# Decoder kernel: the second causal attention's norms, projection and splits moved into its neighbours' loops, norms' roots on GpSimd, experts summed into x, last batch stored by tile

## The chip, the cores and the metric

One core of one Trainium2 chip. The metric is the device time of one execution in microseconds (us). The engines are named as in the profile: PE (TensorE matmul), PEld (its weight loads), DVE (VectorE), ACT (ScalarE), POOL (GpSimd), SP (SyncE, which here only issues DMAs).

## What is computed

Two batches of 512 tokens of width 128 go through two decoder layers. `ln` is a layer norm without weights, `ln1` and `ln2` have weights.

```python
x = x + attn(ln(x))                      # causal, 16 heads of 8, rms norm and rope on q and k
x = x + xattn(ln(x), ctx, ctx, mask)     # 16 heads of 64, 154 context rows, masked
y = ln(x)                                # the "ffn" of layer 0 is a block of its own:
y = y + attention(ln1(y))                #   second causal attention, 16 heads of 8
y = y + moe(ln2(y))                      #   8 experts, top 2, exact gelu
x = x + y
x = x + divergence_attention(ln(x))
x = x + cross_attention_1(ln(x), ctx)
h = ln(x)                                # layer 1's experts: 8 of 512 hidden, top 2, silu
x = x + h + sum_e(gate_e * (silu(h @ we1_e + be1_e) @ we2_e + be2_e))
```

## The kernel before

Every engine has one instruction list, written out by hand; engines meet only in semaphores. The stages follow each other in all lists with the number s that the code gives them: causal attention (s = 0), cross-attention (1) of batch 0 and then of batch 1, causal attention (2), experts (3), divergence attention (4), cross-attention of layer 1 (5), experts (6). A batch is four tiles of 128 tokens. The eight PSUM banks are `bank[0..7]`.

**Layer norm.** DVE's `layer_norm` computes mean and variance (`bn_stats`, `bn_aggr`), writes `ln_var` and signals `log_in`. ACT's `layer_norm`, at a fixed place of ACT's list, computes `exp(-0.5 ln(var))` and signals `log_out`. DVE waits for that, makes one Newton step (`inverse_root`, four small instructions), and writes the four normed tiles. `next_input(s, b)` calls it; for s = 2 it is called twice in a row, x to y and y to z with the weight `ln1_w`.

**Cross-attention, `cross_attention(b)`.** After the queries, PE, DVE, ACT and POOL run a loop of 32 steps, one for a pair of heads and a tile: PE `scores(i)` into banks 0 to 3, DVE `maxima(i)`, ACT `exps(i)`, DVE `invert`, POOL the scaling by the inverse sum, PE `transposes(i - 4)` into banks 4, 5 and 6, copies of them (ACT `copy_pT`, DVE `copy_rT`), PE `values` into bank 7 every four steps, DVE `copy_oT`. Then PE multiplies by Wo and DVE adds bias and result to x (`x_added`). POOL has its 64 steps for both batches in one list, and after them `prepare(2)`.

**Second causal attention, `causal_attention(2)`.** Before its main loop: both batches of x are normed twice, PE turns z (`turn_z`), ACT copies it (`copy_zT`), PE projects to q, k and v (`project_qkv`), ACT and DVE copy these out of PSUM (`copy_qkv`, the head of DVE's `prepare`). Then q and k of batch 0 are split into three bf16 parts by ACT (`first_parts`, `second_parts`) and DVE (`prepare`), those of batch 1 by POOL (`prepare`). PE waits for DVE's `parts_ready`. `keep_busy(n, o)` issues n matmuls whose result nobody reads. A lead of LEAD = 14 maxima follows, then 16 groups g of two heads: `scores(g, c)` for c = 0, 1, 2 on PE, `exps(g, c)` on ACT, eight maxima on DVE, which run 14 ahead, and `values` of four heads in every second group, from g = 2 on. PE's `raw_scores` for maximum n waits for maximum n - 3, since the raw scores rotate through three banks.

**Experts, `experts(s)`.** For each batch and expert, PE `hidden(g)`, ACT gelu or silu, PE `down(g)`, DVE adds gate times result to `total`, which is y (s = 3) or z (s = 6). After a batch's eighth expert DVE adds for s = 6 the bias from bank 1, and then adds `total` to x. SP stores each batch with one DMA.

## Time and profile before

| | us |
|---|---|
| median of 3 runs | 656.66 (656.51 to 656.91) |
| profiled execution, its own time | 657.23 |
| span of that execution in the trace | 655.4 |
| mean granted PE clock | 0.989 |
| PE busy | 591.2 |
| ACT / DVE / POOL busy | 367.6 / 348.4 / 101.4 |

Times in the rows are microseconds from the start of the span, at the end of a row often nanoseconds. In a row of the timeline the first number is the start, the second the length (of all of the xN together), then the engine, the line of the kernel, the operation, output <- inputs and the shape; in brackets stands how long the engine had been idle and what ended that. In a row of busy time by stretches there stand the stretch, its length, the busy us (and instructions) of PE, PEld, DVE, ACT and POOL, the granted PE clock as a share of 2.4 GHz (PEclk), the share of the DMA engines and GB/s.

### The profile page before, as it was taken

To read this page: it belongs to the slowest core of one execution; us is meant where nothing else is said; L and a number is where in the kernel's file an instruction comes from. 1 tells how busy PE (TensorE), PEld (TensorE's weight loads), DVE (VectorE), ACT (ScalarE), POOL (GpSimd) and SP (SyncE) were. 2 spreads that over 40 slices of the span, in tenths; PEclk is the share of its full clock that TensorE was granted. 3 is DMA by queue.
4 is the path that set the end of the run, shared out by engine and by line. 5 is a ranking of instruction groups with operands and counts; after the bars stand their busy time and mean duration, and the time that the engine had idled before them with its cause. 6 is when DMAs were issued, how large, how long until landed. Compare 5 with 4: busy or idle time off the path is not lost. (4 is left out here: it accounts for less than half of the span.)

```text
span 655.4 us, 12368 instructions
## 1 busy us (share of the span) xinstructions
PE 591.2 (90%) x4342; PEld 350.1 (53%) x4359; DVE 348.4 (53%) x1579; ACT 367.6 (56%) x894; POOL 101.4 (15%) x195
## 2 busy tenths in 40 slices
PE   8888988889989999988889798999998899999996
PEld 4534444434446444644444444677656657776775
DVE  6677776646641465567777675655525261312112
ACT  3767786748761777123887683535292464434331
POOL 3276000006540455008000000000000000000000
PEclk9998999999999999999999999999999889999999
DMA  8500000000000000070000000000000000000000
GB/s 231 185 1 2 2 1 3 1 1 0 2 1 0 2 1 1 1 252 6 1 2 2 1 2 1 0 1 1 1 0 1 1 0 1 1 0 17 1 1 17
DMA packets 9550, 12.30 MB, mean 19 GB/s; under 512 B 2312, under 2 KB 7056, under 8 KB 9232
## 3 DMA queue, kind: packets, MB, share of 16 engines
q1 hardware_dynamic: 9488, 11.50, 5.8%
q8 instruction: 35, 0.57, 0.3%
q14 instruction: 27, 0.22, 0.1%
HBM read 10.97 MB, written 0.52 MB: 18 GB/s over the span
## 5 line engine op out<-in xcount | busy, mean ns | idle before, releaser
L1368 DVE CUSTOM_DVE_ANT_0 rest<-bank,con 128x128 bf16<-128x128 f32 (+3 forms) x256 | 112.5, 487 | 46.4 <-PE bank L402 41.7
L896 ACT ACTIVATE pT<-bank 128x512 f32<-128x512 f32 (+1 forms) x192 | 91.5, 534 | 20.5 <-PE bank L420 20.4
L1003 ACT ACTIVATE wide<-bank,cols 128x512 f32<-128x512 f32 x64 | 43.5, 687 | 49.0 <-PE bank L635 48.9
L285 PE MATMUL bank<-halves,ident_bf 128*128 128x512 bf16 x238 | 60.7, 389 | 4.6 <-ACT v L847 1.5
L1514 DVE SCALAR_TENSOR_TENSOR z<-bank,gate,z 128x128 f32<-128x128 f32 x64 | 18.0, 344 | 85.9 <-PE bank L645 85.9
L645 PEld LDWEIGHTS bank<-values_x,wide 128*128 128x128 f32 x512 | 59.5, 192 | 7.2 <-issue 6.9
L952 ACT ACTIVATE pT<-pT,xneg 128x154 f32<-128x154 f32 x128 | 53.0, 416 | 14.4 <-DVE xneg L1419 11.6
L645 PE MATMUL bank<-values_x,wide 128*128 128x128 f32 x512 | 59.6, 275 | 0.0
L635 PE MATMUL bank<-zT,early 128*128 128x512 f32 x128 | 57.9, 595 | 0.0
L402 PE MATMUL bank<-qkT 64*128 64x128 bf16 (+3 forms) x256 | 53.5, 303 | 4.4 <-DVE top L1368 0.7
L1419 DVE CUSTOM_DVE_ANT_0 pT<-bank,mask 128x154 f32<-128x154 f32 x128 | 35.1, 312 | 41.8 <-PE bank L545 41.8
L885 ACT COPY qkT<-bank 128x1024 bf16<-128x1024 bf16 x32 | 32.4, 1012 | 23.9 <-PE bank L377 22.5
L438 PE MATMUL bank<-pT,v 128*9 128x128 f32 (+3 forms) x512 | 42.3, 434 | 3.6 <-DVE x L1267 1.2
L413 PE MATMUL bank<-qmT,qkT 64*128 64x512 bf16 (+3 forms) x256 | 40.6, 304 | 1.8 <-ACT pT L896 1.7
L1193 POOL TENSOR_TENSOR o_quad<-pT,xrs 128x52 f32<-128x52 f32 x64 | 17.4, 273 | 149.4 <-DVE xrs L1427 149.3
L285 PEld LDWEIGHTS bank<-halves,ident_bf 128*128 128x128 bf16 x255 | 23.5, 100 | 30.5 <-issue 9.2
L545 PE MATMUL bank<-kTx,wide 64*128 64x154 f32 x256 | 38.5, 337 | 1.4 <-ACT wide L941 1.4
L1196 POOL TENSOR_TENSOR pT<-pT,xrs 128x256 f32<-128x256 f32 x64 | 39.2, 613 | 0.0
L545 PEld LDWEIGHTS bank<-kTx,wide 64*128 64x128 f32 x256 | 23.6, 185 | 27.0 <-DVE xneg L1419 13.9
L635 PEld LDWEIGHTS bank<-zT,early 128*128 128x128 f32 x128 | 23.2, 190 | 23.7 <-issue 23.4
L645 PEld LDWEIGHTS bank<-w_l,wide 128*128 128x128 f32 x256 | 30.9, 192 | 8.0 <-issue 6.7
L420 PE MATMUL bank<-halves 64*128 64x128 bf16 x512 | 34.2, 218 | 0.0
(259 smaller groups left out, 987.9 us busy)
## 6 DMA issues: line engine op xcount, KB each, us to landing
early<-in_we SPq DMA_DIRECT2D x1, 2048.0 KB, 8.7
w_l<-in_w SPq DMA_DIRECT2D x1, 1024.0 KB, 6.5
x<-in_x SPq DMA_DIRECT2D x2, 256.0 KB, 4.0
early<-in_xWk SPq DMA_DIRECT2D x1, 512.0 KB, 6.4
early<-in_xWv SPq DMA_DIRECT2D x1, 512.0 KB, 7.5
early<-in_xWq SPq DMA_DIRECT2D x1, 512.0 KB, 7.0
early<-in_xWo SPq DMA_DIRECT2D x1, 512.0 KB, 6.0
out_x<-x SPq DMA_DIRECT2D x2, 256.0 KB, 2.3
```

The source lines that it names most:

```text
L285: mm(o[:], ident_bf[:], halves[:].rearrange("p a n -> p (a n)"), start=True, stop=True)
L402: mm(bank[1 + (n_item + hh) % 3][:, 0:(t + 1) * P], qkT[r, g % 4, t * P:t * P + P], qkT[r, g % 4, TOK:TOK + (t + 1) * P], start=True, stop ...
L413: mm(bank[4 + m % 3][:, at:at + (NT - j) * P], qkT[r, g % 4, TOK + j * P:TOK + j * P + P], qmT[r, g % 2, j * P:TOK], start=True, stop=False)
L438: last = mm(bank[7][32 * i:32 * i + VW, j * P:TOK], v9[:, b, j, 4 * k + i, :], pT[:, g % 3, i % 2, PT_AT[j]:PT_AT[j] + w], start=(j == 0), ...
L545: last = mm(bank[2 * (g % 2) + hh][:, 0:CTX], qTx[r, c, t * P:t * P + P], kTx[r, b, c, :], start=True, stop=True)
L635: mm(bank[2 + m % 4][:], w1[n][:, f * P:f * P + P], zT[:, b, :], start=True, stop=True).then_inc(S("h_full"), 1)
L645: last = mm(bank[6 + g % 2][:, t * P:t * P + P], hT[:, (g * fc + c) % 8, t * P:t * P + P], w2[n][:, e * fc + c, :], start=(c == 0), stop=( ...
L896: af(pT[:, g % 3, hh, at:at + w], bank[4 + m % 3][:, 0:w], ACT.Exp)\
L952: last = af(xp[:, g % 4, hh, 0:CTX], xs[:, g % 2, hh, :], ACT.Exp, bias=xneg[:, g % 2, hh:hh + 1], scale=-1.0, accum_out=xsum[:, g % 4, hh ...
L1003: ins = af(hT[:, m % 8, :], bank[2 + m % 4][:], ACT.Silu, bias=be1[:, f:f + 1])
L1196: nc.gpsimd.tensor_tensor(p, p, xrs[:, g % 4, :].unsqueeze(2).to_broadcast([P, 2, P]), ALU.mult)\
L1368: v.tensor_tensor_reduce(s_scr[:, i % 2, 0:w], bank[1 + n_item % 3][:, 0:w], causal[:, TOK - w:TOK], 1.0, LOWEST, ALU.add, ALU.max, top[:, ...
```

## The change

- `next_input(2, 0)` (both norms of batch 0) goes behind cross-attention of batch 0. Inside the loop of batch 1's cross-attention: PE turns z after step 1 and projects after step 3, ACT copies at the same steps and does the first parts at steps 9 and 12 and the second parts at 15 and 18; DVE takes its heads at step 3 (`take_heads`), subtracts at 11 and 14 (`take_rest`), repeats the first parts at 16 (`repeat_first`), and does the third parts at 18 and 21 (`take_third`). PE's `transposes(0)` now waits for these copies, because the projection uses banks 4 to 7. Six `keep_busy` matmuls of that loop go.
- Batch 1: its two norms are cut into `norm_begin` and `norm_end` and laid among DVE's maxima (begin before the first, end and second begin behind maxima 7 and 9, end behind 15). PE turns and projects it in groups 0 and 1 of the main loop through bank 7 (`late_rows`, `late_heads`), ACT copies it there (`copy_late`). PE's first `values` waits for `v_copied` of both batches. The `keep_busy` of 8, 20, 2 and 32 ahead of the attention go.
- The root of every norm from s = 2 on is one POOL instruction, a power of -0.5 on 128x4 (`roots`); ACT's `layer_norm` calls go, and with them two table loads in experts (3). POOL does the roots of batch 0 after 32 of its 64 cross-attention steps, those of batch 1 ahead of its `prepare(2)`.
- Experts add into x; y or z is added to x for both batches ahead of the first expert, and the bias of experts (6) at each batch's seventh.
- The last expert of the last batch writes each token tile into a PSUM bank of its own (`tail_bank`), DVE adds tile by tile, and SP stores batch 1 with four DMAs of one tile each.

The core of the diff (semaphores, declarations, renamed indices left out):

```diff
@@ SP
-            for b in range(NB):
-                sp.wait_ge(x_added, 12 + b + 1)
-                sp.dma_start(out_v[:, tiles(b), :], x[:, tiles(b), :]).then_inc(x_stored, 16)
+            sp.wait_ge(x_added, 13)
+            sp.dma_start(out_v[:, tiles(0), :], x[:, tiles(0), :]).then_inc(x_stored, 16)
+            for t in range(NT):
+                sp.wait_ge(tile_done, t + 1)
+                sp.dma_start(out_v[:, NT + t, :], x[:, NT + t, :]).then_inc(x_stored, 16)
@@ PE, causal_attention
-                if s == 2:
-                    pe.wait_ge(x_added, 2 * s - 1)
-                    keep_busy(8, bank[4])
-                    pe.wait_ge(x_added, 2 * s)
-                for b in range(NB):
-                    turn_z(s, b, z_bank[b])
-                    if s == 2:
-                        keep_busy(20 if b == 0 else 2, bank[5])
-                    project_qkv(s, b)
+                if s == 0:
+                    for b in range(NB):
+                        turn_z(s, b, z_bank[s, b])
+                        project_qkv(s, b)
...
-                keep_busy(12 if s == 0 else 32, bank[4])
...
+                def late_rows():
+                    pe.wait_ge(x_added, 2 * s)
+                    turn_z(s, 1, z_bank[s, 1])
+                def late_heads(part):
+                    if part == 0:
+                        loaded(pe, "att2")
+                        pe.wait_ge(zT_ready, zt_index(s, 1) + 1)
+                    else:
+                        pe.wait_ge(S("qk1_copied"), 2 * part)
+                    for t in range(NT) if part == 2 else (2 * part, 2 * part + 1):
+                        cols_t = slice(2 * P, 3 * P) if part == 2 else slice(0, 2 * P)
+                        w = P if part == 2 else 2 * P
+                        at = t * P if part == 2 else t % 2 * w
+                        last = mm(bank[7][:, at:at + w], zT[:, 1, t * P:t * P + P], w_qkv[n][:, cols_t],
+                                  start=True, stop=True)
+                    last.then_inc(S("late_full"), 1)
@@ PE, main loop: behind raw_scores(at), raw_scores(at + 2), raw_scores(at + 4)
+                    if s == 2 and g == 1:
+                        late_heads(0)
...
+                    if s == 2 and g == 1:
+                        late_heads(1)
...
+                    if s == 2 and g == 0:
+                        late_rows()
+                    if s == 2 and g == 1:
+                        late_heads(2)
@@ PE, cross_attention
+                    if b and i == 0:
+                        pe.wait_ge(sem("a2_v_ready"), 1)
+                        pe.wait_ge(sem("a2_v_copied"), 1)
                     pe.wait_ge(S("p_normed"), g + 1)
...
+                    if b and i == 1:
+                        turn_z(2, 0, z_bank[2, 0])
+                    if b and i == 3:
+                        project_qkv(2, 0)
-                    if i in (1, 2, 3, 8):
+                    if i == 8 or i in (1, 2, 3) and b == 0:
                         keep_busy(4 if i == 8 else 2, bank[7])
@@ POOL
+            def roots(first, count):
+                for n in range(first, first + count):
+                    pool.wait_ge(root_in, n + 1)
+                    nc.gpsimd.tensor_tensor(ln_r0[:], ln_var[:], ln_pow[:], ALU.pow).then_inc(root_out, 1)
             for g in range(NB * XC * NT):
+                if g == XC * NT:
+                    roots(0, 2)
...
+            roots(2, 2)
             prepare(2)
+            roots(4, 4 * NB)
@@ DVE, causal_attention
-                prepare(s)
+                if s == 0:
+                    prepare(s)
+                else:
+                    norm_begin(1, x, True)
...
                 for n_item in range(LEAD):
                     maximum(n_item)
+                    if s == 2 and n_item == 7:
+                        norm_end(1, x, y, True)
+                    if s == 2 and n_item == 9:
+                        norm_begin(1, y, True)
...
                         maximum(n_item)
+                        if s == 2 and n_item == 15:
+                            norm_end(1, y, z, True, ln1_w, z_ready)
@@ DVE, cross_attention
+                    if b and i == 3:
+                        take_heads(2)
+                    if b and i in (11, 14):
+                        take_rest(2, (i - 11) // 3)
+                    if b and i == 16:
+                        repeat_first()
+                    if b and i in (18, 21):
+                        take_third(2, (i - 18) // 3)
                     c, r = divmod(i - 12, NT)
                     if r == 0 and 0 <= c < XC:
                         copy_oT(c)
@@ DVE, experts
+                for b in range(NB):
+                    add_residual(b)
                 for g in range(NB * E):
...
-                        dst = total[:, NT * b + t, :]
+                        dst = x[:, NT * b + t, :]
+                        o = tail_bank[t] if last else bank[6 + g % 2]
...
+                    if s == 6 and e == BIAS_STEP + 1:
+                        add_bias(b)
...
-                    if s == 6:
-                        dve.wait_ge(S("be2_full"), b + 1)
-                        link(v.tensor_tensor(tb, tb, bank[1][:].rearrange("p (t c) -> p t c", t=NT), ALU.add))
-                    v.tensor_tensor(xb, xb, tb, ALU.add).then_inc(x_added, 1)
+                    dve.sem_inc(x_added, 1)
```

## Rows read from the trace of the kernel before

**Rows 1.** The page's first part: busy us, share of the span, instructions.
```profile
PE 591.2 (90%) x4342; PEld 350.1 (53%) x4359; DVE 348.4 (53%) x1579; ACT 367.6 (56%) x894; POOL 101.4 (15%) x195
```

**Rows 2.** Busy time in two stretches: batch 1's cross-attention loop, main loop of attention 2.
```profile
217.10:266.70 49.60, 45.58 (x274) 23.26 (x276) 28.16 (x173) 35.51 (x143) 26.90 (x64) 1.00 0.01 1
311.10:396.10 85.00, 72.57 (x924) 36.66 (x924) 61.16 (x283) 66.73 (x130) 0.00 (x0) 1.00 0.01 2
```

**Rows 3.** Timeline from the end of cross-attention to attention 2's main loop.
```profile
271.37 7.41 PE L602 MATMUL bank<-early,wide 128*128 128x128 f32 x64
271.95 0.87 DVE L1225 BATCH_NORM_STATS2 ln_stats<-x 128x6 f32<-128x128 f32 x4
273.95 0.16 DVE L1217 TENSOR_TENSOR ln_t<-ln_r 128x4 f32<-128x4 f32 x1 [0.51 <-ACT ln_r L805]
279.84 0.69 DVE L1240 TENSOR_TENSOR z<-z,rows 128x512 f32<-128x512 f32 x1
287.60 2.85 PE L335 MATMUL bank<-w_qkv,zT 128*128 128x384 f32 x8 [1.45 <-ACT zT L809]
291.01 0.49 DVE L1260 COPY v<-bank 128x128 f32<-128x128 f32 x2
303.25 0.62 PE L377 MATMUL bank<-ident_bf,slots 128*128 128x128 bf16 x8 [0.48 <-DVE slots L1339]
305.24 0.29 DVE L1368 CUSTOM_DVE_ANT_0 rest<-bank,con 128x128 bf16<-128x128 f32 x1 [2.05 <-PE bank L402]
311.13 0.55 PE L413 MATMUL bank<-qmT,qkT 64*128 64x512 bf16 x2
```

**Rows 4.** Timeline: first maximum and first transposes of batch 1's cross-attention.
```profile
217.79 0.32 DVE L1419 CUSTOM_DVE_ANT_0 pT<-bank,mask 128x154 f32<-128x154 f32 x1 [9.06 <-PE bank L545]
220.87 0.44 PE L561 MATMUL bank<-con,pT 128*128 128x128 f32 x2
```

**Rows 5.** Timeline of the same loop in its steady part.
```profile
231.85 0.41 PE L561 MATMUL bank<-con,pT 128*128 128x128 f32 x2 [0.48 <-DVE pT L1434]
232.35 0.67 DVE L1439 COPY wide<-bank 128x512 f32<-128x512 f32 x1
233.24 1.08 PE L576 MATMUL bank<-pT,values_x 128*64 128x512 f32 x4
```

**Rows 6.** Timeline: DVE's three copies of the first parts, in attention 0 and 2.
```profile
28.03 0.82 DVE L1339 COPY slots<-slots 128x1024 bf16<-128x1024 bf16 x3
297.31 2.49 DVE L1339 COPY slots<-slots 128x1024 bf16<-128x1024 bf16 x3
```

**Rows 7.** Busy time of one group (g = 1) of attention 2's main loop.
```profile
316.40:321.70 5.30, 3.73 (x46) 1.99 (x45) 4.38 (x21) 4.76 (x10) 0.00 (x0) 1.00 0.00 0
```

**Rows 8.** Busy time in stretches where the PE clock fell (PEclk, third from the end).
```profile
58.00:60.00 2.00, 1.26 (x18) 0.85 (x18) 1.93 (x6) 1.70 (x5) 1.92 (x4) 1.00 0.00 0
60.00:62.00 2.00, 0.99 (x12) 0.73 (x12) 1.81 (x7) 0.78 (x2) 0.91 (x1) 0.71 0.00 0
467.90:529.00 61.10, 54.45 (x283) 35.33 (x285) 28.40 (x138) 27.20 (x86) 0.00 (x0) 0.92 0.00 1
```

**Rows 9.** Timeline: where ACT's norm roots stand in the way.
```profile
396.91 0.20 ACT L804 ACTIVATE ln_log<-ln_var 128x4 f32<-128x4 f32 x1 [0.39 <-DVE ln_var L1230]
...
505.79 0.17 DVE L1217 TENSOR_TENSOR ln_t<-ln_r 128x4 f32<-128x4 f32 x1 [1.04 <-ACT ln_r L805]
```

**Rows 10.** Groups by line: ACT's exps, two POOL tensor_tensor (xcount | busy us, mean ns).
```profile
L952 ACT ACTIVATE pT<-pT,xneg 128x154 f32<-128x154 f32 x128 | 53.0, 416 | 14.4 <-DVE xneg L1419 11.6
...
L1196 POOL TENSOR_TENSOR pT<-pT,xrs 128x256 f32<-128x256 f32 x64 | 39.2, 613 | 0.0
...
L1175 POOL TENSOR_TENSOR rope_c<-con,qk_w 128x32 f32<-128x32 f32 x2 | 0.5, 251 | 0.1
```

**Rows 11.** Timeline: the end of the span.
```profile
650.12 1.13 DVE L1514 SCALAR_TENSOR_TENSOR z<-bank,gate,z 128x128 f32<-128x128 f32 x4 [2.45 <-PE bank L645]
652.72 0.39 SPq L274 DMA_DIRECT2D out_x<-x  x1
```

More of the change, by code:

```diff
@@ L867, in causal_attention, with second_part @@
+            def second_part(s, i):
+                dst, at = ((qs_b[0], 3 * HD), (ks_b[0], HD))[i]
+                act.wait_ge(sem(f"a{s}_rest1"), i + 1)
+                nc.scalar.copy(dst[:, :, at:at + HD], rest_b[:, 0, i]).then_inc(sem(f"a{s}_part2"), 1)
             def causal_attention(s):
                 S = lambda name: sem(f"a{s}_{name}")
[L869 to L873 removed]
@@ L918, in causal_attention @@
                     exps(g, 0)
+                    if s == 2 and g == 1:
+                        copy_late(0)
                     if s == 0 and g < 2:
@@ L1220, in inverse_root, with norm_begin @@
                 link(v.tensor_tensor(r, r0, tmp, ALU.mult))
-            def layer_norm(b, src, dst, weight=None, done=None):
-                norms[0] += 1
+            def norm_begin(b, src, by_pool):
                 for t in range(NT):
@@ L1229, in layer_norm, with norm_end @@
                 link(ins)
-                v.tensor_scalar(ln_var[:], ln_mv[:, :, 1], EPS_LN, None, ALU.add).then_inc(log_in, 1)
-                dve.wait_ge(log_out, norms[0])
-                dve.wait_ge(log_in, norms[0])
+                ins = v.tensor_scalar(ln_var[:], ln_mv[:, :, 1], EPS_LN, None, ALU.add)
+                if by_pool:
+                    roots[0] += 1
+                    ins.then_inc(root_in, 1)
+                else:
+                    norms[0] += 1
+                    ins.then_inc(log_in, 1)
+            def norm_end(b, src, dst, by_pool, weight=None, done=None):
+                if by_pool:
+                    dve.wait_ge(root_out, roots[0])
+                    dve.wait_ge(root_in, roots[0])
+                else:
+                    dve.wait_ge(log_out, norms[0])
+                    dve.wait_ge(log_in, norms[0])
                 inverse_root(ln_r[:], ln_r0[:], ln_var[:], ln_t[:])
@@ L1244, in layer_norm @@
                     ins.then_inc(done, 1)
+            def layer_norm(b, src, dst, weight=None, done=None, by_pool=False):
+                norm_begin(b, src, by_pool)
+                norm_end(b, src, dst, by_pool, weight, done)
             def next_input(s, b):
```

210 lines of the change are left out of this document (129 added, 81 removed).

## The prediction, made before the changed kernel was run

> **What bounds the kernel now.** I read the page's first part, then the chain that ended last, then busy time by stretches, then the timeline at each place that the diff touches. PE is busy 591 us of 655 [rows 1], but a part of that is `keep_busy`, so its share says little where other engines are the slow ones. In batch 1's cross-attention loop PE is busy 45.6 of 49.6 us, ACT 35.5, DVE 28.2, POOL 26.9 [rows 2]: PE sets the pace, and work put there on DVE or ACT is free only as long as it makes PE wait for nothing. In the main loop of attention 2 it is 72.6, 66.7 and 61.2 of 85 [rows 2]: all three are near the bound and hand work around, so little fits in without cost. Between the two lies a stretch in which PE does almost nothing useful: the last product of cross-attention ends at 278.78 (271.37 + 7.41), and the first transposes of the split q and k start at 303.25, when DVE's last copy is done; the main loop starts at 311.13 [rows 3]. This gap of 24.47 us is what the main part of the change is after. The other parts are short serial pieces on DVE, ACT and SP.
>
> **Part by part.** The sum is made against the profiled execution's own 657.23 us (span 655.4, 1.8 around it); the median of the runs is 656.66, 0.57 lower, which is taken off at the end.
>
> *A. The gap goes: -24.5.* `turn_qk(0)` waits for the v copies and `parts_ready`, all done in the loop by then, and not for `x_added`. It starts as the last product ends.
>
> *B. Batch 0's part, now ahead of and in the cross-attention loop: +6.2.* The two norms took 8.58 us on DVE (271.95 to 280.53) [rows 3]. They now stand where DVE idles 9.06 us before its first maximum [rows 4]; this hides them, unless POOL's root is over 0.2 us dearer than ACT's (below). If that cover were gone they would cost their excess. At step 3 PE projects. ACT's copy of z follows its exps of steps 0 and 1, which start 0.6 behind the first maximum (217.79) [rows 4] and take two instructions of 0.42 each [rows 10], 1.7 for both; the copy is done at about 220.7, so the projection of 2.85 us ends at 223.55. DVE's v copies ended 1.05 us behind the projection before (291.50 against 290.45) [rows 3]; so `transposes(0)` runs at about 224.65, not 220.87 [rows 4]: +3.8. Queued behind this wait on PE are `scores(5)` and all that follows; ACT, DVE and POOL wait for those. Nothing gives it back, since PE sets the pace. The six `keep_busy` that go stood in idle time and are worth nothing.
> Later DVE pieces count only where PE waits for DVE soon after. `take_rest(0)` at step 11 (0.65) stands right before `copy_rT`, for which the transposes already wait 0.48 us [rows 5]: +0.6. `repeat_first` at step 16 stands ahead of `copy_oT`, which ends at 233.02 for `values` at 233.24 [rows 5], a margin of 0.2. Its three copies took 0.82 us together in attention 0, where POOL was idle, and 2.49 in attention 2, where POOL was casting [rows 6]. These are the bounds; in the loop POOL is busy about half of the time [rows 2], so I take 1.7, less the margin, plus what the next step loses: +1.6. `take_rest` at 14 and `take_third` at 18 and 21 (about 1.2 each) stand where DVE idles over 1 us: +0.2. ACT's four pieces of 0.6 us spread over ten steps are hidden by its 14 idle us of 49.6 [rows 2]. The sum is 6.2, with bounds 4.9 and 8.5.
> The Trainium skill (SBUF: State Buffer, Who interferes with whom) says that DVE copies in a two-port mode and GpSimd lock each other out for whole instructions. The pair of rows agrees, 0.82 against 2.49 [rows 6]; by that rule alone the three copies would cost 2.3 here, and the sum would be 0.7 longer.
>
> *C. Batch 1's part, in the lead and groups 0 and 1: +8.5.* In the lead DVE is the bound, PE's `raw_scores` being tied to maxima three back. First +3.8 there, in three steps. DVE begins with its addition to x and the first half of a norm, 2.3 us, where its first maximum came 1.99 us after `turn_qk(0)` (305.24 against 303.25) [rows 3]: +0.35. `norm_end` behind maximum 7 is four small instructions and the tiles, 1.95 us from 273.95 on; `norm_begin` behind 9 is 1.5 (271.95 to 273.44) [rows 3]. PE's `scores(0, 0)` stands behind raw score 13, which waits for maximum 10, behind all three: 0.35 + 1.95 + 1.5 = 3.8. Then, in group 0, `norm_end` with the weight behind 15 is 2.65, of which DVE's idle time in group 0 (0.9 of 5.3 as in rows 7) takes some: +1.9; raw score 19 waits there and with it `late_rows`. In group 1 PE gets 2.9 us more (the 2.85 of the projection [rows 3], in three pieces) and ACT 2.1 (three copies), but each copy follows its piece, and each next piece its copy; ACT has 0.5 us free in a group [rows 7]. Own work alone gives 1.6, strict alternation with PE 3.5: +2.8. POOL's split of batch 1 starts some 15 us into the attention, takes 14, and is wanted only for group 8, 40 us later: 0. The removed `keep_busy` of the gap are in A. Bounds 6 and 10.
>
> *D. PE clock: +1.* In attention 0 the granted clock fell from 2.4 to 1.2 GHz within 60 to 62, after PE had been busy 1.26 of 2 us and then 0.99 of 2 [rows 8]. In the new lead PE idles more than that: of the 3.3 us around maxima 8 to 10 it works about 0.8. I expect a fall there. Group 0 is DVE's, which hides most of it; bounds 0 and 4.
> The Trainium skill (TensorE: Matmul & The Clock Gate, Part 1) says that the array runs throttled by default and that only sustained activity releases it. It speaks against taking out 62 `keep_busy` matmuls and for this fall; by row and rule the term is the same one.
>
> *E. Roots on POOL.* ACT's root costs DVE 0.51 us [rows 3]. Before this trace no power op is seen. POOL's small tensor_tensor takes 0.25 [rows 10], with two semaphore hops of 0.05 to 0.08 it is 0.35 from below; from above, one of 128x256 takes 0.61 [rows 10], so 0.75. A power costs more than a product: I take 0.6. It is on the path behind attention 2, experts (3) and the divergence attention: +0.3 for three. In (5, 1) DVE waited 1.04, since ACT's root stood behind `queries(0)` [rows 9]; now 0.6: -0.4. In group 15 ACT idled 0.39 and then did two instructions of 0.2 ahead of its last exps [rows 9], on the chain: -0.6. The two table loads that go lie where PE is busy without a gap: 0. The norms ahead of experts (6) are covered by 12 `keep_busy`: 0.
>
> *F. Experts.* The final addition to x, one DVE instruction of the shape of line 1240 (0.69 [rows 3]), leaves the chain behind experts (3): -0.7. The two put ahead of the experts add 1.4 us to DVE before its first accumulation, which PE needs only at `down(2)`, 6 us later: 0. If that cover were gone it would be 1.4 in each of the two.
>
> *G. End: -2.2.* The last accumulation began at 650.12, the store was issued at 652.72 [rows 11]. Now the last tile's own instruction is a quarter of the four (0.34) and the store follows at 650.5. Its transfer, 64 KB for 256, I leave as it is, 2.7 to the span's end; it can only be shorter, by up to 0.5. SP's other stores (0.39 each [rows 11]) fit between tiles 0.9 us apart. The load of the experts' weights waits for `x_added` 4, which comes 6 us later and is wanted 240 us later: 0.
>
> Sum: -24.5 + 6.2 + 8.5 + 1.0 + 0.3 - 0.4 - 0.6 - 0.7 - 2.2 = -12.4. 657.23 - 12.4 = 644.8, and less 0.57: **644.3** as a median.
>
> **Rivals.**
> 1. *The inserts cost more.* The DVE and POOL locks take their upper bounds (B at 8.5), the alternation in group 1 too (C at 10), and PE stays at half clock through group 1 (D at 4). All together add 6.8: 651; any two, 648 to 650. For it: rows 6 and 8. Against it: POOL is idle in the lead, and DVE covers the slow PE.
> 2. *PE keeps its clock.* In the stretch from 467.9 to 529 PEclk is 0.92 [rows 8], that is 9.8 us of 61.1 at 1.2 GHz (twice 0.08 of it), at its end, ahead of experts (6). The stages ahead become 0.4 us tighter. If the fall doesn't come, half of the 9.8 goes, less some 0.9 where DVE's norm is next: 4 us; and with no fall in the lead another 1: 639.
> 3. *Slower than before: the power on POOL is dear.* Each us over 0.6 costs three times on the path, twice for batch 0 ahead of cross-attention, once in (5, 1), and from 3 us on in the lead too. The gain of 12.4 is gone when a root takes about 2.7 us; at 3 us the time is 659. For it: nothing in the trace prices a power. Against it: it is four numbers a partition.
> 4. *The gap's gain is not had*, because PE's first `turn_qk` still waits for a late split: the last piece is at step 21 of 32, 15 us before, so this needs a gross misreading; it would give 655 to 658.
>
> **How the numbers follow.** Forecast (642 to 647.5): 0.56. Rival 1: 0.18. Rival 2: 0.19. Rival 3: 0.04. Rival 4: 0.03, evenly spread over the three signs. Range 638.5 to 650: it holds the forecast, rival 2 and most of rival 1. A difference under 0.2% (1.3 us) can't be told from none here. Faster: 0.56 + 0.18 + 0.19 + 0.01 = 0.94; same 0.01; slower 0.05.
>
> **What would show it.** Right: `turn_qk(0)` at about 285 (B gives +6.2 on 278.8), with PE's `transposes(0)` of batch 1 near 224.7; the main loop's first scores at 296.6, 11.7 behind it; group 2 some 15.3 behind that (twice 5.3, and 4.7); root to root 0.6 us; the store issued right behind a 0.34 us instruction. Wrong: a PE wait at step 17 over 3 us, PEclk under 1.00 for more than one stretch of the loop, a POOL instruction over 1 us at each norm, or `transposes(0)` waiting for ACT rather than DVE. It would be wrong most easily through C, where three engines wait in a ring and I added waits by hand.

## The result and the profile after: faster, by less than half of what was forecast

| | before | changed |
|---|---|---|
| median | 657.1 us (18 runs, 654.04 to 660.87) | 651.36 us (18 runs, 648.09 to 656.9) |
| ratio to before | | 0.9928, 95% interval 0.9900 to 0.9957 |
| profiled execution, its own time | 657.23 us | 650.46 us |
| its span | 655.4 us | 648.7 us |
| mean granted PE clock in it | 0.989 | 0.976 |

The kernel became 0.7% faster by the ratio (4.7 us on 656.7; the medians lie 5.7 apart), where 644.3 was forecast, 12.4 less than before. The range, from 638.5 to 650, does not hold the median. Most of the miss is in one stretch, groups 2 to 15 of attention 2. Executions over 1.5% above the fastest of their kernel are left out of the ratios: none of these two kernels, but in the experiments one of six of the quarters (653.28 us), two of six of the halves (654.9) and one of six of fill (651.89), with which those ratios would be 0.983, 0.984 and 0.986.

The page of the changed kernel, busy time (answers to [rows 1]) and the granted clock in 40 slices:

```profile
PE 582.6 (90%) x4284; PEld 346.2 (53%) x4299; DVE 348.4 (54%) x1579; ACT 359.8 (55%) x861; POOL 113.9 (18%) x208
...
PEclk9998998999999999996989799999999989999999
```

DVE is busy for the same 348.4 us; POOL has 12.5 more, 12.1 of it the twelve powers (below). Beside dips that before had too (near 60 us and ahead of experts (6)) the clock shows new ones, the deepest in attention 2, from 292 to 373 us. With half clock for (1 - 0.976) x 2 x 648.7 = 31 us against 14 before, PE spent 17 us more at 1.2 GHz.

The timeline of the changed kernel at the places that answer to [rows 3, 4]: the projection inside the cross-attention loop, `transposes(0)`, the first turn of q and k, the first scores, and a later group:

```profile
223.07 2.85 PE L342 MATMUL bank<-w_qkv,zT 128*128 128x384 f32 x8 [1.23 <-ACT zT L850]
...
227.02 0.44 PE L595 MATMUL bank<-con,pT 128*128 128x128 f32 x2 [0.64 <-DVE v L1350]
...
286.58 0.61 PE L398 MATMUL bank<-ident_bf,slots 128*128 128x128 bf16 x8
...
297.35 0.92 PE L434 MATMUL bank<-qmT,qkT 64*128 64x512 bf16 x2
...
323.30 0.40 PE L409 MATMUL bank<-ident_bf,slots 128*128 128x128 bf16 x4 [2.05 <-DVE slots L1489]
```

The gap is gone: `turn_qk(0)` starts at 286.58, with no idle time before it, for 303.25. The stages ahead, which the change does not touch, were 1.7 us later already in this execution (the addition of batch 0's cross-attention to x is at 209.73 for 208.04; a clock fall in attention 0, at 99 to 103, is one that before did not have), so the inserts in the loop cost 286.74 - 278.78 - 1.7 = 6.3 at the end of the last product. Scores (0, 0) come 10.77 behind `turn_qk(0)`, for 7.88. Group 2 begins at 312.62, 15.27 behind them, for 10.57. Up to here the kernel is 9.1 us ahead of before, 10.8 without what attention 0 had lost. The last product of `values`, however, ends at 396.90 for 400.27, only 3.4 ahead. This is where the gain went.

Busy time of the changed kernel in this main loop, by stretches (it answers to the second row of [rows 2]; columns as there):

```profile
297.30:320.70 23.40, 20.78 (x199) 11.98 (x201) 16.97 (x72) 16.36 (x33) 10.27 (x15) 0.79 0.19 52
320.70:328.40 7.70, 5.53 (x54) 2.50 (x52) 6.57 (x23) 4.56 (x9) 2.41 (x3) 0.78 0.01 3
328.40:362.80 34.40, 29.91 (x382) 15.89 (x380) 24.77 (x116) 27.05 (x52) 0.00 (x0) 0.99 0.01 2
362.80:396.90 34.10, 29.96 (x358) 13.64 (x360) 20.32 (x96) 22.34 (x45) 1.01 (x1) 0.91 0.01 2
```

The second row is one group, which took 5.3 us before [rows 7] and takes 7.7 here, at a clock of 0.78 and with POOL busy 2.4 us where it was idle. What POOL does to it is seen when its timeline is laid beside DVE's. POOL and DVE in the changed kernel:

```profile
320.93 1.15 POOL L1225 TENSOR_TENSOR wide<-rest,wide 128x512 bf16<-128x512 f32 x1
322.04 1.15 POOL L1226 TENSOR_TENSOR wide<-rest,wide 128x512 bf16<-128x512 f32 x1
```

```profile
321.00 1.12 DVE L1488 TENSOR_SCALAR slots<-top 128x8 bf16<-128x8 f32 x1
322.16 1.08 DVE L1489 SCALAR_TENSOR_TENSOR slots<-top,slots 128x8 bf16<-128x8 f32 x1
...
328.29 0.19 DVE L1488 TENSOR_SCALAR slots<-top 128x8 bf16<-128x8 f32 x1
328.51 0.20 DVE L1489 SCALAR_TENSOR_TENSOR slots<-top,slots 128x8 bf16<-128x8 f32 x1
```

Two DVE instructions on eight numbers a partition, which write a group's maxima into the split q, take 0.19 and 0.20 us when POOL is idle. Beside POOL's subtractions they take 1.12 and 1.08, and each ends 0.04 to 0.05 us behind the POOL instruction that it lies beside (322.12 against 322.08, 323.24 against 323.19). PE's `turn_qm` waits for the second of them, 2.05 us, and the clock falls right behind (324 to 328). DVE's maxima are not lengthened by POOL: one on 128x256 takes 0.42 us at 317.46, beside a subtraction of 1.16, and 0.42 at 324.65, with POOL idle. Whether this pair is the cause, and whether it is all of it, is what most of the experiments ask.

The root on POOL, in the changed kernel, behind the first batch of experts (3) (it answers to the row at 273.95 in [rows 3] and to [rows 9]):

```profile
403.58 0.17 DVE L1303 TENSOR_SCALAR ln_var<-ln_mv 128x4 f32<-128x4 f32 x1
403.83 1.01 POOL L1258 TENSOR_TENSOR ln_r<-ln_var,ln_pow 128x4 f32<-128x4 f32 x1 [8.68 <-DVE ln_var L1303]
...
404.87 0.16 DVE L1290 TENSOR_TENSOR ln_t<-ln_r 128x4 f32<-128x4 f32 x1 [1.12 <-POOL ln_r L1258]
```

A power on four numbers a partition takes 1.01 us, and DVE idles 1.12, for 0.51 with ACT. I had taken 0.6, in bounds of 0.35 to 0.75.

The end of the changed kernel (it answers to [rows 11]):

```profile
645.09 1.96 SPq L281 DMA_DIRECT2D out_x<-x  x4
646.34 0.35 DVE L1659 SCALAR_TENSOR_TENSOR x<-bank,gate,x 128x128 f32<-128x128 f32 x1 [0.54 <-PE bank L684]
```

From the start of the last accumulation to the end of the span it is 648.7 - 646.34 = 2.4 us, for 655.4 - 650.12 = 5.3: 2.9 less.

### The profile page after: what moved, and what is told of

The parts are those of the page before. It is cut to its first block and busy times, and to the rows that moved or that the text cites. A ratio compares the mean times of both kernels' runs of the same rounds, so it can differ in the third digit from the quotient of the medians.

```text
span 648.7 us, 12237 instructions
## 1 busy us (share of the span) xinstructions
PE 582.6 (90%) x4284; PEld 346.2 (53%) x4299; DVE 348.4 (54%) x1579; ACT 359.8 (55%) x861; POOL 113.9 (18%) x208
## 5 line engine op out<-in xcount | busy, mean ns | idle before, releaser
L1659 DVE SCALAR_TENSOR_TENSOR x<-bank,gate,x 128x128 f32<-128x128 f32 x128 | 36.2, 345 | 107.1 <-PE bank L684 106.8
L423 PE MATMUL bank<-qkT 64*128 64x128 bf16 (+3 forms) x256 | 56.0, 318 | 7.7 <-DVE top L1481 4.2
L673 PE MATMUL bank<-zT,early 128*128 128x512 f32 x128 | 59.6, 609 | 0.0
L1258 POOL TENSOR_TENSOR ln_r<-ln_var,ln_pow 128x4 f32<-128x4 f32 x12 | 12.1, 1011 | 240.4 <-DVE ln_var L1303 240.4
L461 PE MATMUL bank<-pT,v 128*9 128x128 f32 (+3 forms) x512 | 43.8, 445 | 3.0 <-DVE x L1357 1.2
L292 PE MATMUL bank<-halves,ident_bf 128*128 128x512 bf16 x172 | 43.5, 380 | 2.8 <-ACT values_x L865 1.5
L434 PE MATMUL bank<-qmT,qkT 64*128 64x512 bf16 (+3 forms) x256 | 42.4, 318 | 1.5 <-ACT pT L952 1.5
L1264 POOL TENSOR_TENSOR o_quad<-pT,xrs 128x52 f32<-128x52 f32 x64 | 19.1, 299 | 132.4 <-DVE xrs L1546 132.4
L673 PEld LDWEIGHTS bank<-zT,early 128*128 128x128 f32 x128 | 23.7, 195 | 24.8 <-issue 24.5
L441 PE MATMUL bank<-halves 64*128 64x128 bf16 x512 | 35.9, 226 | 0.0
```

The source lines that it names most:

```text
L292: mm(o[:], ident_bf[:], halves[:].rearrange("p a n -> p (a n)"), start=True, stop=True)
L423: mm(bank[1 + (n_item + hh) % 3][:, 0:(t + 1) * P], qkT[r, g % 4, t * P:t * P + P], qkT[r, g % 4, TOK:TOK + (t + 1) * P], start=True, stop ...
L434: mm(bank[4 + m % 3][:, at:at + (NT - j) * P], qkT[r, g % 4, TOK + j * P:TOK + j * P + P], qmT[r, g % 2, j * P:TOK], start=True, stop=False)
L461: last = mm(bank[7][32 * i:32 * i + VW, j * P:TOK], v9[:, b, j, 4 * k + i, :], pT[:, g % 3, i % 2, PT_AT[j]:PT_AT[j] + w], start=(j == 0), ...
L673: mm(bank[2 + m % 4][:], w1[n][:, f * P:f * P + P], zT[:, b, :], start=True, stop=True).then_inc(S("h_full"), 1)
```

## The experiments

Theory 1: the gain was given back because POOL's split of batch 1, which lay in the gap before, now lies beside the main loop and holds up DVE's shortest instructions, and because PE, made to wait there, drops to half clock; the power on POOL costs another 0.6 us wherever it is waited for. Rivals: POOL's split is simply late; the inserts themselves cost more than priced; the clock is a consequence and costs nothing. Ratios are to the kernel before, run on the same chip, with 95% intervals.

### Shorter POOL instructions: quarters and halves

The split of batch 1 for attention 2 is done over four (or two) slices instead of one, the casts through a helper like the one shown for the subtractions. Values and order are the same:

```diff
+                if s == 2:
+                    some = [slice(i * NT * H // 4, (i + 1) * NT * H // 4) for i in range(4)]
...
+                    def less(dst, a_, b_):
+                        for n in some:
+                            ins = tt(dst[:, n], a_[:, n], b_[:, n], ALU.subtract)
+                        return ins
...
+                    less(rest[:, 0], qk[:, 0], qs[:, :, 0:HD])
+                    link(less(rest[:, 1], qk[:, 1], ks[:, :, 0:HD]))
...
+                    return
```

*Quarters* (pool_small):

> GpSimd's split of batch 1 for the second causal attention in instructions of a quarter of the size, so that none is longer than about 0.5 us; the values are the same. Theory 1 (VectorE's short 128x8 bf16 instructions can't end before GpSimd's 1.15-us instruction beside them does, which makes TensorE wait 2.05 us at 321 to 323 and its clock fall at 324): the four short VectorE instructions come down from 1.12, 1.08, 0.50 and 0.53 to 0.2 to 0.4 us, the fall at 324 (3.4 us at half clock) goes if the wait was its cause, 1.5 to 2 us less in all. Rival (the wait comes from GpSimd's part being late, or from the order of the ring, not from the length of its instructions): the short instructions stay as they are or the wait is put down to another releaser; within 0.3 us of the changed kernel, or slower by the overhead of some 40 more instructions on GpSimd if its end sets the start of batch 1's heads.

Measured: 643.54 us, ratio 0.9803 (0.9780 to 0.9826), where the changed kernel has 0.9928: 8 us less, four times what I expected, and by itself enough to bring the kernel to the 644.3 of the forecast. DVE's two instructions and PE's wait in its trace:

```profile
320.83 0.47 DVE L1517 TENSOR_SCALAR slots<-top 128x8 bf16<-128x8 f32 x1
321.34 0.32 DVE L1518 SCALAR_TENSOR_TENSOR slots<-top,slots 128x8 bf16<-128x8 f32 x1
```

```profile
321.72 0.40 PE L409 MATMUL bank<-ident_bf,slots 128*128 128x128 bf16 x4 [0.64 <-DVE slots L1518]
```

The wait is 0.64 for 2.05, and the clock no longer falls behind it. The 4 us from 324 on, first in the changed kernel, then in this one:

```profile
324.00:328.00 4.00, 3.88 (x30) 1.60 (x27) 3.08 (x13) 2.98 (x6) 0.00 (x0) 0.57 0.01 2
```

```profile
324.00:328.00 4.00, 3.88 (x53) 1.39 (x53) 2.98 (x15) 3.10 (x7) 3.92 (x13) 1.00 0.00 0
```

POOL is done at 328.4, not at 323.2, so the rival that it is simply late falls: it got 5 us later and the kernel faster. By stretches, on the same cuts by group as above:

```profile
297.30:320.40 23.10, 20.60 (x197) 11.87 (x198) 16.17 (x72) 16.22 (x33) 10.02 (x30) 0.78 0.19 52
320.40:325.70 5.30, 4.42 (x55) 2.10 (x56) 4.81 (x21) 4.59 (x9) 5.15 (x21) 1.00 0.02 5
325.70:359.70 34.00, 29.51 (x379) 15.60 (x380) 25.12 (x118) 27.04 (x52) 2.70 (x7) 1.00 0.01 2
359.70:391.80 32.10, 27.95 (x359) 13.19 (x360) 20.37 (x96) 22.30 (x45) 1.01 (x1) 1.00 0.01 2
```

The group takes 5.3 us again, as before the change. The last stretch is 2.0 shorter too, since there the clock does not fall (0.91 in the changed kernel, at 361 to 369, around PE's wait for the second addition to x). From scores (0, 0) to the last values it is 94.5 us for 99.6. The first row keeps its 0.78: the fall in groups 0 and 1 stays.

Most of the 8 us comes with the granted clock. The changed kernel's own executions go from 648.3 us at 0.979 to 656.8 at 0.961; carried on to the 0.986 of the quarters that would be 644.9, an estimate from these two points. The quarters take 643.4 there, 1.4 less, as much as the wait got shorter. The other 6 to 7 us go with fewer us at half clock.

*Halves* (pool_half):

> GpSimd's split of batch 1 in halves of its instructions (about 0.6 us the longest ones), between the changed kernel (1.15 us) and the quarters. Theory 1 (VectorE's short bf16 instruction ends with GpSimd's instruction beside it): the worst of VectorE's 128x8 instructions takes about 0.6 us, half of 1.12; TensorE's wait at the turn of the slots is about half of 2.05 us; the time lies between the two, nearer to the quarters' if the second fall of the clock goes too, 644 to 648 against 651.4 and 643.5. Rival (any change of the split's timing moves the chance of a clock fall, and length has nothing to do with it): VectorE's instructions are no shorter in order of size, and the time falls in the clusters of the changed kernel.

Measured: 643.44 us, ratio 0.9786 (0.9760 to 0.9811), not told apart from the quarters. In attention 2 the longest of DVE's 128x8 instructions was 0.43 us (the profiled execution is one of the two at 654.9 us, with 44 us at half clock; with POOL idle the pair takes 0.18 and 0.20 in it, as elsewhere). The pair, and POOL beside it:

```profile
328.06 0.43 DVE L1517 TENSOR_SCALAR slots<-top 128x8 bf16<-128x8 f32 x1
328.52 0.32 DVE L1518 SCALAR_TENSOR_TENSOR slots<-top,slots 128x8 bf16<-128x8 f32 x1
```

```profile
326.68 2.80 POOL L1220 CAST wide<-rest 128x256 bf16<-128x256 f32 x8
329.56 2.55 POOL L1225 TENSOR_TENSOR wide<-rest,wide 128x256 bf16<-128x256 f32 x4
```

I had expected a time between the two. There is none, but this is no clean test of a length between them: here DVE's pair lies beside casts of 0.35 us and not beside the halved subtractions of 0.64. What the pair takes beside those no trace shows.

### The same pattern in the kernel before

Looking for the pattern I found it in the trace of before, in attention 0, where POOL splits batch 1 beside the main loop. DVE, and PE's wait, in the kernel before:

```profile
59.13 0.71 DVE L1375 TENSOR_SCALAR slots<-top 128x8 bf16<-128x8 f32 x1
59.87 1.08 DVE L1376 SCALAR_TENSOR_TENSOR slots<-top,slots 128x8 bf16<-128x8 f32 x1
```

```profile
61.01 0.61 PE L388 MATMUL bank<-ident_bf,slots 128*128 128x128 bf16 x4 [1.64 <-DVE slots L1376]
```

POOL beside them:

```profile
58.64 1.15 POOL L1163 TENSOR_TENSOR wide<-rest,wide 128x512 bf16<-128x512 f32 x1
59.75 1.15 POOL L1164 TENSOR_TENSOR wide<-rest,wide 128x512 bf16<-128x512 f32 x1
```

This is the very place of [rows 8], which I had read for the clock only. So the kernel before can test theory 1 without any of the change: quarters in its attention 0 and nothing else (split0_before).

```diff
+                if s == 0:
+                    some = [slice(i * NT * H // 4, (i + 1) * NT * H // 4) for i in range(4)]
...
+                    less(rest[:, 0], qk[:, 0], qs[:, :, 0:HD])
+                    link(less(rest[:, 1], qk[:, 1], ks[:, :, 0:HD]))
```

> The kernel before, in which only GpSimd's split of batch 1 in attention 0 is in quarter instructions. Its trace has the same pattern as the changed kernel's attention 2: at 59.13 and 59.87 VectorE's two 128x8 instructions take 0.71 and 1.08 us beside GpSimd's of 1.15, TensorE waits 1.64, and its clock falls for 3.4 us. Theory 1 (the short VectorE instruction ends with the GpSimd instruction beside it): both come down to 0.2 to 0.5, the wait to about 0.5, the fall at 60 goes: 1.0 us for the wait and 1.0 to 1.5 for the clock, in all 2 to 2.5 us less than before, ratio 0.9965. Rival (in attention 2 the quarters helped because of what the change had put beside them): no difference, ratio 1.000.

Measured: 655.27 us, ratio 0.9957 (0.9929 to 0.9985), as theory 1 had it. Its trace:

```profile
58.43 0.26 DVE L1404 TENSOR_SCALAR slots<-top 128x8 bf16<-128x8 f32 x1
58.73 0.21 DVE L1405 SCALAR_TENSOR_TENSOR slots<-top,slots 128x8 bf16<-128x8 f32 x1
```

```profile
58.99 0.40 PE L388 MATMUL bank<-ident_bf,slots 128*128 128x128 bf16 x4 [0.31 <-DVE slots L1405]
```

The wait is 0.31 for 1.64, and this execution (650.70 us) has no fall in its whole length up to 640 us. It is one of the two fastest of twelve; the others' mean clocks, down to 0.981, say that most still have falls, and not where.

The kept traces of all kernels, one execution of each, say the same. Eleven have the whole split in attention 0, and each of them has a fall that begins between 60 and 62 us; the three with quarters there have none at this place. Of the kernels that have the change, four keep the whole split in attention 2, and each has PE's wait of 2.04 or 2.05 us and a fall that begins between 323 and 326; of the seven with quarters or halves none has that fall. A fall at about 320 in one trace of the kernel before with a changed end (tail_only, below) came with POOL idle, so this is not the only way to one.

### The roots back on ACT where they are waited for

(act_roots) Four of twelve roots (ACT's calls for them are left out here):

```diff
...
-                    layer_norm(b, y, z, ln2_w, done=z_ready, by_pool=True)
+                    layer_norm(b, y, z, ln2_w, done=z_ready, by_pool=b == 0)
...
-                    layer_norm(b, x, z, done=z_ready, by_pool=s > 3)
+                    layer_norm(b, x, z, done=z_ready, by_pool=(s, b) in ((4, 0), (5, 1), (6, 1)))
```

> Four of the twelve roots, those whose normalised rows the next stage waits for at once ((3,1), (4,1), (5,0), (6,0)), go back to ScalarE's queue; the other eight stay on GpSimd. Theory 1 (the power on GpSimd costs 0.62 us more a root wherever it is on the path: 1.13 to 1.16 us from variance to root against 0.51): 4 x 0.62 = 2.5 us less than the changed kernel, or 1.9 if (6,0) was still covered in part; with a smaller effect if ScalarE must switch its table for a power. Rival (the cost of a root is in the links around it, whoever computes it, and ScalarE is at its exps when the root comes): within 0.5 us of the changed kernel. The changed kernel should read about 650.5 in the profiled state, this one 648 to 648.6.

Measured: 647.4 us, ratio 0.9869 (0.9833 to 0.9905), 3.9 less than the changed kernel, though the intervals just touch. On top of the quarters (small_act):

> Split in quarters, and the four roots that are waited for at once back on ScalarE. Theory 1 (two independent costs): the quarters' 643.5 less 4 x 0.62 = 2.5, that is 641.0, or 641.6 if one of the four is hidden. Rival (ScalarE's roots only helped by moving a clock fall, as 3.4 us at half clock were gone at 525): within 0.7 us of 643.5.

Measured: 640.51 us, ratio 0.9757 (0.9725 to 0.9789), 3.0 less than the quarters alone, with intervals that overlap. The root behind the first batch of experts (3), with ACT, in act_roots:

```profile
403.15 0.17 DVE L1307 TENSOR_SCALAR ln_var<-ln_mv 128x4 f32<-128x4 f32 x1
403.35 0.20 ACT L845 ACTIVATE ln_log<-ln_var 128x4 f32<-128x4 f32 x1 [1.22 <-DVE ln_var L1307]
403.59 0.21 ACT L846 ACTIVATE ln_r<-ln_log 128x4 f32<-128x4 f32 x1
403.83 0.16 DVE L1294 TENSOR_TENSOR ln_t<-ln_r 128x4 f32<-128x4 f32 x1 [0.51 <-ACT ln_r L846]
```

That is 0.51 for 1.12: four times 0.61 is 2.4 us, and the two measured differences, 3.9 and 3.0, agree with it within their intervals. At equal granted clock act_roots is 2.1 to 2.7 us below the changed kernel (649.0 for 651.4 at 0.974, for instance), which speaks against the rival that only a clock fall moved. The root at the end of layer 1's cross-attention, which I had called covered by `keep_busy` ahead of experts (6), is on the path too: in the changed kernel PE's first transposes there start at 523.53, behind DVE's tiles of z, after a wait of 1.47 us, which is 0.85 in act_roots.

### Dummy matmuls in the waits

Three kernels here, and a fourth below, put `keep_busy` into PE's waits, to ask what the falls of the clock are worth. In the lead, in group 0 and in group 10 (fill):

```diff
-                raw_scores(10, LEAD - 10)
+                if s == 2:
+                    keep_busy(4, bank[4])
+                    raw_scores(10, 2)
+                    keep_busy(5, bank[4])
+                    raw_scores(12, 2)
+                else:
+                    raw_scores(10, LEAD - 10)
...
+                    if s == 2 and g == 0:
+                        pe.wait_ge(x_added, 2 * s)
+                        keep_busy(5, bank[7])
...
+                    if first and new and s == 2:
+                        keep_busy(6, bank[0])
```

> Dummy matmuls of 128x512 in four places where TensorE waits: 4 and 5 in the lead of the second causal attention, 5 in group 0 where the norms' input is awaited, 6 ahead of group 10's values. They add about 20 x 0.21 = 4.3 us of TensorE work at full clock, meant to lie in waits. Theory 1 (the half-clock stretches at 297 to 308, 324 to 328 and 361 to 369 took back part of the gain; each us at half clock costs about 0.5 us where TensorE bounds): the 10.2 us of the first stretch at half clock goes for the most part, and the last one; up to 20 us less at half clock, and 3 to 6 us less in time if TensorE bounds there, 1 to 3 if VectorE does half of the time. Rival (VectorE bounds the main loop and the clock follows from its pace): the half-clock stretches go, the time stays within 0.5 us or rises by what of the 4.3 us does not lie in waits.

Measured: 646.2 us, ratio 0.9844 (0.9797 to 0.9891): 5.5 less than the changed kernel, about what theory 1 gives where TensorE bounds. So the clock is not a mere consequence that costs nothing. The gain is all in the clock: at 0.979, which both kernels had, this one took 651.5 and 651.9 us for 648.1 and 648.6, so the dummies themselves cost about 3. No dummy stands in the wait of 2.04 us that ends at 321, and the fall behind it is there as before. The stretch from 297 to 308, first in the changed kernel, then in this one:

```profile
297.00:308.00 11.00, 8.87 (x61) 5.48 (x61) 8.80 (x38) 6.02 (x11) 1.00 (x1) 0.53 0.42 117
```

```profile
297.00:308.00 11.00, 9.20 (x84) 5.24 (x85) 9.44 (x43) 7.43 (x15) 0.60 (x1) 1.00 0.39 108
```

At full clock group 2 begins 13.70 us behind scores (0, 0) for 15.27, so the fall in groups 0 and 1 cost at least 1.6. The lead itself, from `turn_qk(0)` to scores (0, 0), took 10.77 in both.

With the quarters, the four roots and only the two fills in the lead (best):

> As the run with the quarters and four roots on ScalarE, and 9 dummy matmuls in the lead of attention 2 (4 and 5, ahead of raw scores 10 and 12), where the clock fell for 10.2 us in every run without them. Theory 1 (VectorE covers part of this stretch: the lead and group 0 are its own; only the copies between TensorE and VectorE in turn grow): the fall at 297 goes, 1 to 2 us less, 639 to 640. Rival (VectorE covers all of it): no difference. Rival 2 (TensorE sets the pace there, 0.5 us for each of the 10.2): 5 us less, 636.

Measured: 645.79 us, ratio 0.9810 (0.9766 to 0.9855), slower than without the fills (0.9757) or equal to it; all three numbers expected were missed. The fall at 297 went, but the profile has one in the cross-attention loop, where the projection, 2.85 us in the changed kernel, took

```profile
222.37 5.34 PE L342 MATMUL bank<-w_qkv,zT 128*128 128x384 f32 x8 [0.88 <-ACT zT L856]
```

This place is ahead of the dummies, and act_roots, fill, the halves and small_act fell there too, so the dummies did not bring it. The runs fall in two groups, 639.5 us at a mean clock of 0.995 (two) and 645.7 to 648.3 at 0.981 or 0.976 (four). So I put fills there as well, 3 ahead of the transposes of z and 5 ahead of the projection, in the place of those in the lead (loop_fill):

```diff
                     if b and i == 1:
+                        keep_busy(3, bank[7])
                         turn_z(2, 0, z_bank[2, 0])
                     if b and i == 3:
+                        keep_busy(5, bank[7])
                         project_qkv(2, 0)
```

> Quarters in attention 2, four roots on ScalarE, and 8 dummy matmuls in batch 1's cross-attention loop, 3 ahead of the transposes of z and 5 ahead of the projection, where TensorE waits 0.77 and 1.23 us; the change had taken six out of this loop. In five of eight profiled executions of kernels with the inserts the clock fell at 220 to 228 and the projection took 4.5 to 5.3 us for 2.85. Theory 1 (the fall comes from these waits, and the dummies that went were worth something): no fall at 220, the projection takes 2.85 us, 1.5 to 2 us less where it fell, 639 as a median for 640.5, and a narrower spread. Rival (the fall follows from the place of the falls before it): the fall stays, or the time does not differ; the dummies cost up to 0.5 us, since they take the place of a wait only in part.

Measured: 642.27 us, ratio 0.9772 (0.9739 to 0.9805). The fall at 220 was gone from its profile, but one of 6.8 us at half clock stood at 357 to 365, where small_act's profile had none, and the time did not differ from that without the fills. The rival, that a fall follows from the place of the falls before it or that the time does not differ, stands.

### Both attentions in quarters

On the changed kernel with four roots on ACT, without (both_small) and with (both_fill) the dummies of the loop:

> Quarters in both attentions, four roots on ScalarE, on the changed kernel. Theory 1 (the same gain as in the kernel before, each by itself): 640.5 less 2 to 2.5, that is 638 to 638.5. Rival: 640.5.

> All of it: quarters in both attentions, four roots on ScalarE, dummies in the cross-attention loop. Theory 1: 640.5 - 2.2 - 1.5 = 636.8, with a granted clock of 0.99 and only the fall in the lead left. Rival: 638 to 640.

Measured: 641.23 us, ratio 0.9743 (0.9711 to 0.9774), and 640.4 us, ratio 0.9734 (0.9702 to 0.9765). Neither is told apart from small_act's 0.9757. The quarters' further gain of 0.4% in attention 0, had by itself in the kernel before, is not seen here; its size lies inside the intervals. In both profiles the fall at 60 is gone, but both have one at 357, where small_act's has none, besides one at 217 (both_small) or 267 (both_fill), for 221 in small_act. Any of the three is 2.4 to 2.7% faster than the kernel before and beats both kernels.

### The end and the experts alone

Undone in the changed kernel (old_tail), and done alone in the kernel before (tail_only); the edit is the diff's part in experts and SP:

```diff
-                for b in range(NB):
-                    add_residual(b)
+                total = y if s == 3 else z
...
-                        dst = x[:, NT * b + t, :]
-                        o = tail_bank[t] if last else bank[6 + g % 2]
+                        dst = total[:, NT * b + t, :]
```

> The part of the change in the experts undone: the sums are gathered in the other buffer again and added to x at the end, the bias ahead of the last add, and the output of batch 1 leaves in one transfer. All else as in the changed kernel. Theory (the end of the run was shortened by 2.24 us of VectorE's chain and about 0.7 us of the shorter last transfer, and 0.7 us by the missing add behind experts(3)): 3 to 3.7 us slower than the changed kernel. Rival (the sum formed elsewhere; four transfers in place of one cost what they save): 0 to 1.5 us slower.

> The kernel before with the part of the change in the experts and the output alone: sums into x, bias ahead, last product by tiles, five transfers. Nothing else. Theory (parts F and G of the forecast with the measured shorter transfer): 2.2 + 0.7 + 0.7 = 3.6 us less than before, ratio 0.9945. Rival (what the undone part gave, 3.4 us at the same granted clock, came in part from another place): 1 to 2 us less.

Measured: 654.39 us, ratio 0.9971 (0.9947 to 0.9996), 2.8 slower than the changed kernel; and 652.07 us, ratio 0.9930 (0.9904 to 0.9956), 4.6 faster than before. Both intervals hold the 3.6 of the sum. At equal clock the two agree closely: at 0.979, 651.7 against 648.1 to 648.6; at 0.992, 651.9 to 652.6 against 655.5 to 656.0 before. The other side of this is that the small part alone (0.9930) does as much as the whole change (0.9928), and that the large one, moves and roots, came to 0.3% by itself (old_tail, 0.9971), where A to E of the prediction make 9.5 us. Only with POOL's instructions cut does the large part pay. The end of tail_only's trace:

```profile
651.68 1.95 SPq L278 DMA_DIRECT2D out_x<-x  x4
652.92 0.35 DVE L1540 SCALAR_TENSOR_TENSOR x<-bank,gate,x 128x128 f32<-128x128 f32 x1 [0.54 <-PE bank L650]
```

Its span is 655.3, so here too 2.4 us lie between the start of the last accumulation and the end.

## Why the prediction was wrong

The direction was right, and so was the main part, A. The step that failed is the last but one of C: "POOL's split of batch 1 starts some 15 us into the attention, takes 14, and is wanted only for group 8, 40 us later: 0." With the copies of [rows 6] before my eyes I asked only when its result is wanted, not what its instructions do to the engine that they run beside. The runs showed in its place DVE instructions of 0.2 us that take 1.1, a PE wait of 2.05, and falls of the clock: 5.1 us in the profiled execution, 8 in the ratios. Two of the signs that were named for being wrong are there: PEclk under 1.00 in more than one stretch of the loop, and a POOL instruction over 1 us at each norm.

- **A**, -24.5: right. No idle time stands before `turn_qk(0)`.
- **B**, +6.2: measured +6.3, in part by luck, since the shares differ. `transposes(0)` was 4.4 late (227.02 less 220.87 and less the 1.7 from before) for 3.8, in part because the roots were dearer than the 0.2 us that the cover allowed; the rest of the inserts then cost 1.9 for 2.4.
- **C in the lead**, +3.8: measured +2.9 (10.77 for 7.88). **Groups 0 and 1**, +4.7: measured +4.7 (15.27 for 10.57), the clock fall's share of about 1.6 within it, so the work alone is nearer to 3 and the agreement is luck.
- **C, POOL's split**, 0: the failed step. It ran from 312.87 to 323.19. Groups 2 to 15 took 84.3 us for 78.6, +5.7, or 6.3 without the 0.6 that E gained in the last of them; with quarters 79.2. So 5.1 us in the profiled execution go with the length of POOL's instructions, and in the ratios 1.2%, 8 us. In the group itself it is 2.4 us, of which 1.4 is the shorter wait and the rest the clock; the fall at 361 to 369 went with it (2.0), but while all four traces with the whole split have one there, so have four of the seven with shorter instructions, so that it follows from them is not shown. How the rest of the 8 us divides between falls that POOL brings and falls that merely come and go is open.
- **D**, +1 for a fall in the lead: the fall came at 297 to 308, behind the lead and not in it, and cost at least 1.6, within the bounds. What I did not have is that the clock falls in several places of the loops, and differently from run to run.
- **E**, -0.7 in all: the power is 1.01 us, outside my bounds, and one more root was on the path. Three times +0.6, once +0.6 ahead of experts (6), no gain in (5, 1), the -0.6 of group 15 had: about +1.8. The ratios of the two kernels with the roots on ACT say 3.0 and 3.9 for four of them.
- **F** and **G**, -2.9: measured 3.4 to 3.6 at equal clock; the last transfer got 0.7 shorter, more than the 0.5 I had allowed.
- **Rival 2** had a part: ahead of experts (6) the half-clock time went from 10.2 to 3.4 us.

The misses together: +6.3 in groups 2 to 15, +2.5 for the roots, +1.7 in attention 0, less 0.9 in the lead, 1.0 for D, which is already within groups 0 and 1, and 0.7 at the end. That is +7.9, and 5.7 lie between 644.8 and the profiled 650.46. The 2.2 left over are about what 6.8 fewer us at half clock ahead of experts (6) would give back; this part is inferred, no kernel took it apart.

Could the trace of before have told? Yes. Rows 8 show POOL busy 1.92 of the 2 us ahead of the fall, and the timeline there shows two 0.2-us instructions of DVE at 0.71 and 1.08 and a PE wait of 1.64. The Trainium skill (SBUF — State Buffer, Who interferes with whom) says that whoever issues first holds the shared pair of ports for its whole instruction and that the other blocks, for DVE's two-port modes and for DVE instructions with two SBUF inputs beside POOL's reads. The trace agrees, also for an instruction on eight numbers a partition (0.19 alone, 1.12 beside a 1.15-us one). I had used this rule for three long copies and not for the shortest instructions of the loop.

The spread of this kernel deserves a word. Its runs cluster by the clock that was granted: 648.1 to 648.6 us at 0.979, 649.7 to 650.5 at 0.976, 651.3 to 651.4 at 0.974, 653.2 to 653.3 at 0.971, 656.6 to 656.9 at 0.961. Tail_only goes from 648.0 at 1.000 to 657.0 at 0.982. There 9.0 us come with (0.018 x 2 x 652 =) 23.5 more at half clock: about 0.4 us for each. Which waits bring a fall in a given execution stays open: fills removed those that they were put beside, and others appeared.

## What to carry to other kernels

When work of POOL is moved beside DVE's loop, price what its longest instruction does to DVE's shortest: of the two kinds seen here, on 128x8 in SBUF, each ended only when the POOL instruction beside it had. Maxima out of PSUM did not grow, so look for this instruction by instruction. Cutting POOL's instructions in two or four went with 8 us here, most of it by the clock, and the longer time on POOL cost nothing on the path. And a stretch in which the clock falls is to be read for the wait ahead of it, not only for the clock.

## What the runs showed of the hardware

- A POOL tensor_tensor with a power on 128x4 takes 1.01 us (12.1 us for twelve), for about 0.25 of a product on 128x32 [rows 10]; from variance to root it is 1.12 us against ACT's two instructions at 0.51.
- DVE instructions on 128x8 take 0.19 and 0.20 us alone, 1.12 and 1.08 beside POOL's of 1.15 us, 0.18 to 0.47 beside its quarters of 0.24 (casts) and 0.39 us (subtractions).
- POOL's split in quarters runs from 312.8 to 328.4 where the whole one runs from 312.9 to 323.2: 5 us more on POOL, nothing on the path.
- DVE's maximum on 128x256, with its first input in PSUM, takes 0.42 us with POOL idle and 0.42 beside a POOL subtraction of 1.16.
- Executions of one kernel differ in steps of 1 to 3 us, and the granted clock steps with them. PE was at 1.2 GHz for 3.4 us in the changed kernel from 324 on (0.57 as the mean over 4 us), and for 6.8 us from 361 on.
